# Statistics of the first two layer norms for half of the units moved from VectorE to ScalarE, in a Mamba and experts block

**Trace summary.** One profiled execution on the slowest core, in us unless ns is written; L12 is line 12 of the kernel. 1 busy time (PEld: TensorE's weight loads), 2 busy tenths in 40 slices (PEclk: granted clock), 3 DMA queues, 4 the chain that ended last, 5 costly groups with the idle time before them and its releaser, 6 DMA issues.

```text
span 105.3 us, 1996 instructions; the slowest of 8 cores (104.5 to 105.3 us)
## 1 busy us (share of the span) xinstructions
PE 91.5 (87%) x572; PEld 78.8 (75%) x572; DVE 83.5 (79%) x274; ACT 59.9 (57%) x138; POOL 62.6 (59%) x102
## 2 busy tenths in 40 slices
PE   0496599998998989998979989789999979999890
PEld 0393396886896669975659968679998979999880
DVE  5679978999999979964771759589569999999921
ACT  5100666577399650425859254658996748397620
POOL 5127738791297699999539413330967549669600
PEclk9999755589999999999999999999999999999999
DMA  2598997100000000000000000000000000000101
GB/s 48 125 287 232 276 284 278 58 0 0 0 6 3 3 0 0 0 3 0 6 0 0 0 0 0 0 6 0 0 0 0 0 3 6 0 0 0 55 1 50
DMA packets 3726, 4.56 MB, mean 43 GB/s; under 512 B 386, under 2 KB 3075, under 8 KB 3460
## 3 DMA queue, kind: packets, MB, share of 16 engines
q1 hardware_dynamic: 3572, 4.30, 14.1%
q10 hardware_dynamic: 144, 0.13, 0.4%
HBM read 4.17 MB, written 0.26 MB: 42 GB/s over the span
## 4 chain that ended last, share of the span: by engine, by line
PE 30%; DVE 29%; POOL 14%; issue 10%; ACT 6%; DMA 5%; POOLq 1%; SPq 1%; DVEq 0%
PE bank L233 29%; DVE cv L830 6%; DMA xin<-in_xin 5%; POOL late L1241 4%; DVE stats L789 3%; ACT bank L740 2%; DVE h L819 2%; POOL rstd L1116 2%; POOL pick_r L1101 2%; DVE late L1053 1%; DVE bank L951 1%; DVE yt L957 1%; POOLq L130 1%; DVE mv L794 1%; ACT combB L733 1%
## 5 line engine op out<-in xcount | busy, mean ns | idle before, releaser
L1241 POOL TENSOR_TENSOR late<-late,tbc 128x512 f32<-128x512 f32 x12 | 15.5, 1288 | 8.6 <-DVE tbc L1068 8.1
L233 PE MATMUL bank<-w_hi,wexp_hi 128*128 128x256 f32 x64 | 19.2, 300 | 0.0
L233 PE MATMUL bank<-w_lo,wexp_hi 128*128 128x256 f32 x64 | 18.0, 281 | 0.3 <-DVE w_lo L994 0.3
L233 PE MATMUL bank<-w_hi,wexp_lo 128*128 128x256 f32 x64 | 17.9, 279 | 0.0
L740 ACT ACTIVATE bank<-bank,b1e_half 128x256 f32<-128x256 f32 x32 | 12.8, 445 | 5.0 <-PE bank L233 4.8
L1053 DVE SCALAR_TENSOR_TENSOR late<-bank,vec,combB 128x256 f32<-128x256 f32 x32 | 13.6, 475 | 1.1 <-issue 1.1
L233 PEld LDWEIGHTS bank<-w_lo,wexp_hi 128*128 128x128 f32 x64 | 12.0, 188 | 0.5 <-DVE w_lo L994 0.5
L233 PEld LDWEIGHTS bank<-w_hi,wexp_hi 128*128 128x128 f32 x64 | 12.0, 188 | 0.3 <-issue 0.2
L233 PEld LDWEIGHTS bank<-w_hi,wexp_lo 128*128 128x128 f32 x64 | 12.1, 188 | 0.1
L1245 POOL TENSOR_TENSOR wexp_lo<-late,wexp_hi 128x512 fp32r<-128x512 f32 x8 | 10.3, 1290 | 2.8 <-ACT wexp_hi L745 2.8
L1116 POOL TENSOR_TENSOR rstd<-var_e,minus_half 128x2 f32<-128x2 f32 x14 | 10.2, 730 | 1.2
(11 more groups left out here) (205 smaller groups left out, 242.1 us busy)
## 6 DMA issues: line engine op xcount, KB each, us to landing
late<-in_moe_w1T SPq DMA_DIRECT2D x2, 1024.0 KB, 10.7
xin<-in_xin SPq DMA_DIRECT2D x4, 128.0 KB, 5.8
wp<-in_in_projT SPq DMA_DIRECT2D x1, 322.0 KB, 5.6
wmod<-in_wmod SPq DMA_DIRECT2D x1, 256.0 KB, 8.1
w1m<-in_mlp_w1T SPq DMA_DIRECT2D x1, 256.0 KB, 10.5
w2m<-in_mlp_w2T SPq DMA_DIRECT2D x1, 256.0 KB, 9.1
out<-xb SPq DMA_DIRECT2D x2, 128.0 KB, 2.1
wmod<-in_wmod ACTq DMA_DIRECT2D x1, 128.0 KB, 2.7
```

What stands on the lines that cost most here:

```text
L233: mm = lambda o, l, r, start, stop: pe.matmul(o, l, r, start=start, stop=stop, skip_group_check=True)
L1241: tt(acc[:, m_, :, :], acc[:, m_, :, :], gg[:, n % RG, :, :], ALU.add).then_inc(S["acc_added"], 1)
```

**Old kernel.**

- time, median of 3: 106.8 us (106.74 to 106.92)
- time of the profiled execution: 107.06 us
- its span on the slowest core: 105.3 us (cores 104.5 to 105.3)
- busy: PE / DVE / ACT / POOL: 91.5 / 83.5 / 59.9 / 62.6 us
- from 0 to 21 us: DVE / ACT busy: 16.93 / 8.42 us
- from 21 to 43 us: DVE / ACT busy: 20.76 / 13.40 us
- granted TensorE clock, 13 to 21 us: 0.50

**Task.**

```python
x = L0_attn_x                                   # (4, 1024, 128)
mod = (_silu(L0_c) @ L0_wmod).reshape(L0_c.shape[0], 6, 1, -1)
sa, ca, ga, sb, cb, gb = (mod[:, i] for i in range(6))
h = _layernorm(x, axis=-1) * (1 + ca) + sa      # first norm, eps 1e-5
# block: r = layernorm(h) * ln1_w + ln1_b       (second norm, of h)
#   z, xBC, dt = split(r @ in_proj_w.T); dt = softplus(dt + dt_bias)
#   xBC = silu(causal conv of 4 taps over xBC); state-space scan with A = -exp(A_log)
#   y = (y + xs * D) * silu(z), RMS norm, @ out_proj_w.T; h = h + y
#   h = h + mlp(layernorm(h)) with an exact gelu
x = x + ga * block(h)
h = _layernorm(x, axis=-1) * (1 + cb) + sb      # then 8 experts, the top 2 of each token weighted
x = x + gb * ffn(h)
```

**Change tried.** For the third and fourth unit in the order (0 and 3) both norms' statistics are made by ScalarE: a Copy scaled by -1/D whose accumulator gives minus the mean, then a Square with that as bias, whose accumulator gives the sum of squared deviations, for each chunk. The passes' outputs go to tiles that are written again later. `statx 0`, `statx 3` and the statistics in `h 0` and `h 3` leave VectorE. GpSimd scales the sum by 1/D and no longer makes `mshift` for these units. All four lists are new: the six `warm` matmuls at the head of TensorE's list become one before `logit 2`, copies of expert weights, dt steps, taps and GpSimd's steps move.

```diff
@@ -57,48 +57,47 @@
     "tensor": """
-        moda 0 6, warm 0 4, warm 1 0, warm 2 7, warm 3 7, warm 4 7, warm 5 7, rowp 0 1, tapw 0 3, n1T 1 2, modb
-        0 4, n1T 2 6, dtp 1 7, dtp 2 2, convx 2 3, convy 2 4, n1T 0 5, convp 2 6, dtp 0 0, n1T 3 2, convy 0 7,
-        convx 0 1, dtp 3 1, convx 1 6, btm 2 4, xtm 2 5, convp 0 0, convy 1 2, convp 1 3, g 2 7, cum 2 4, z 2 0,
...
+        moda 0 4, rowp 0 2, tapw 0 1, modb 0 7, n1T 1 5, n1T 2 2, dtp 1 1, dtp 2 0, convx 2 3, convy 2 5, convp
+        2 7, n1T 0 0, convx 0 1, convy 0 0, n1T 3 2, dtp 0 4, z 2 5, convx 1 6, dtp 3 4, convy 1 7, convp 0 3,
+        convp 1 4, cum 2 0, btm 2 0, seg 0 2, btm 0 1, xtm 2 3, xtm 0 5, g 2 1, btm 1 6, seg 1 0, convx 3 6, suf
...
     "scalar": """
-        loads 0, setup 0, n1 1, rows 0, u 1, n1 2, halo 0, u 2, hi 0, hi 1, n1 0, ew 0, tap3 2, u 0, n1 3, convp
-        2, u 3, xtanh 2, tap3 0, exps 1, ew 1, convp 0, tap3 1, btm 2, convp 1, hi 2, xtanh 0, ecs 2, z 2, btm
-        0, hi 3, hi 4, xtanh 1, btm 1, z 3, dec 0, decay 0, decay 1, tap3 3, xtanh 3, hi 5, squares 2, yzT 2,
...
+        loads 0, setup 0, rows 0, sx 0, sx 3, n1 1, n1 2, u 1, u 2, halo 0, sh 0, hi 0, hi 1, sh 3, tap3 2, n1
+        0, ew 0, n1 3, u 0, convp 2, tap3 0, hi 2, u 3, hi 3, xtanh 2, ew 1, hi 4, tap3 1, hi 5, exps 1, z 2, hi
+        6, xtanh 0, convp 0, ecs 2, convp 1, btm 2, xtanh 1, decay 0, btm 0, btm 1, dec 0, tap3 3, decay 1, z 3,
+        hi 7, ecs 3, xtanh 3, squares 2, yzT 2, convp 3, decay 2, decay 3, v 2, btm 3, gelus 1, gelu 0, gelu 1,
...
     "vector": """
-        setup 0, silu 0, statx 1, moda 0, cent 1, statx 2, h 1, cent 2, h 2, statx 0, taps 0, cent 0, statx 3, h
-        0, gains 0, dte 0, cent 3, dt 0, h 3, dt 1, dt 2, dt 3, dt 4, tap 6, chosen 0, tap 7, dt 5, tap 8, B 2,
-        dt 6, C 2, dt 7, x 2, dt 8, dte 1, dt 9, tap 0, dt 10, tap 1, dt 11, dt 13, dt 12, dt 14, tap 2, dt 15,
-        xdt 2, B 0, tap 3, gm 2, dt 16, B 1, dt 17, tap 4, dt 18, tap 5, dt 19, dt 20, dt 21, dt 22, dt 23, dt
-        24, dt 25, x 0, z 2, x 1, xdep 0, xdep 1, wt 0, tap 9, wt 1, tap 10, H0 0, tap 11, H 1, z 3, x 3, yt 2,
...
+        setup 0, silu 0, statx 1, moda 0, cent 1, statx 2, h 1, cent 2, chosen 0, h 2, taps 0, cent 0, cent 3, h
+        0, h 3, gains 0, dte 0, tap 6, tap 7, dt 0, tap 8, C 2, dt 1, dt 2, B 2, dt 3, tap 0, dt 4, tap 1, dt 5,
+        dt 6, dte 1, dt 7, x 2, dt 8, dt 9, tap 2, dt 10, tap 3, dt 11, dt 13, dt 12, dt 14, tap 4, dt 15, tap
+        5, dt 16, dt 17, B 0, x 0, dt 18, z 2, dt 19, B 1, dt 20, x 1, dt 21, dt 22, dt 23, gm 2, dt 24, dt 25,
+        xdt 2, wt 0, xdep 0, xdep 1, wt 1, tap 9, tap 10, z 3, H0 0, tap 11, H 1, x 3, yt 2, y 2, yz 2, B 3, C
+        3, x2 2, H 2, xdt 3, gm 3, n2 2, wt 2, wt 3, H 3, x4 2, yt 3, n4 2, y 3, yz 3, wlo 2, lg 2, top 2, comb
...
     "gpsimd": """
-        setup 0, rx 1, rx 2, rh 1, rh 2, rx 0, rh 0, rx 3, A 0, rh 3, w2m 0, lo 0, m1a 0, m1a 1, lo 1, behind 0,
-        rows 0, xde 0, behind 1, xde 1, Ddiag 0, dw 0, m1a 2, xb 0, pick 0, lo 2, Hd 0, m1a 3, xb 1, lo 3, wout
-        0, lo 4, ry 2, lo 5, Hd 1, r2 2, xde 2, Hd 2, q 2, lo 6, r4 2, lo 7, ry 3, r2 3, add 1, q 3, add 2, lull
...
+        setup 0, rx 1, rx 2, rh 1, rh 2, rx 0, rx 3, A 0, rh 0, rh 3, lo 0, Ddiag 0, lo 1, rows 0, m1a 0, m1a 1,
+        behind 0, behind 1, m1a 2, dw 0, xb 0, xde 0, pick 0, lo 2, xde 1, Hd 0, lo 3, wout 0, w2m 0, wo 0, m1a
+        3, ry 2, Hd 1, lo 4, r2 2, q 2, xde 2, Hd 2, lo 5, lo 6, lo 7, r4 2, ry 3, lull 2, r2 3, add 1, xb 1, q
...
@@ -165,6 +164,7 @@
 
 
         xin = sb("xin", [P, NU, CU, D]); stats = sb("stats", [P, 4, NU, CU, 6]); mv = sb("mv", [P, 4, NU, CU, 2])
+        negmean = sb("negmean", [P, 2, NU, CU]); ssd = sb("ssd", [P, 2, NU, CU])
         var_e = sb("var_e", [P, 5, NU, CU]); rstd = sb("rstd", [P, 5, NU, CU]); shift = sb("shift", [P, NU, CU]); mshift = sb("mshift", [P, NU, CU])
         cent = sb("cent", [P, NU, CU, D]); h = sb("h", [P, NU, CU, D]); n1_sb = cent
         up = sb("up", [P, HALO + PU * W]); um = sb("um", [P, HALO + MU * W])
@@ -209,6 +209,7 @@
         chunks = lambda u: slice(u * CU, (u + 1) * CU)
 
         nth = lambda u: FIRST.index(u) + 1
+        by_act = lambda u: FIRST.index(u) >= GROUP
         prefix = [u for u in FIRST if u < PU]
         assert [FIRST.index(u) for u in prefix] == [0, NU // GROUP] and prefix == [1, 0]
         cth = lambda u: CONV.index(u) + 1
@@ -594,7 +595,7 @@
         @block.scalar
         def _(act):
             f = act.activation
-            sets = [0]
+            sets, means = [0], [0]
 
             def load_set(func):
 
@@ -625,6 +626,25 @@
             def u_(u):
                 act.wait_ge(S["n1T_ps"], nth(u))
                 f(own(u), where["n1T", u][:, 0:W], ACT.Identity, bias=V["ln1b"], scale=V["ln1w"]).then_inc(S["u_ready"], 1)
+
+            def stats(src, junk, which, u, done):
+
+                for c in range(CU):
+                    m = f(junk[:, c, :], src[:, c, :], ACT.Copy, scale=-1.0 / D, accum_out=negmean[:, which, u, c:c + 1])
+                m.then_inc(S["mean_made"], 1)
+                means[0] += 1
+                act.wait_ge(S["mean_made"], means[0])
+                for c in range(CU):
+                    m = f(junk[:, c, :], src[:, c, :], ACT.Square, bias=negmean[:, which, u, c:c + 1], accum_out=ssd[:, which, u, c:c + 1])
+                m.then_inc(S[done], 1)
+
+            def sx(u):
+                act.wait_ge(x_loaded[u], 16)
+                stats(xin[:, u], h[:, u], 0, u, "sx_ready")
+
+            def sh(u):
+                act.wait_ge(S["h_ready"], nth(u))
+                stats(h[:, u], cent[:, u], 1, u, "sh_ready")
 
             def halo(u):
 
@@ -744,7 +764,7 @@
                 act.wait_ge(S["wexp0_loaded" if e < E // 2 else "wexp1_loaded"], 16)
                 f(wexp_hi[:, e, :], wexp[:, e, :], ACT.Copy).then_inc(S["wexp_hi_ready"], 1)
 
-            parts = dict(loads=loads_, rows=rows_, setup=setup, n1=n1, u=u_, halo=halo, tap3=tap3, convp=convp, ew=ew_, xtanh=xtanh, btm=btm, z=z,
+            parts = dict(loads=loads_, rows=rows_, setup=setup, n1=n1, u=u_, halo=halo, sx=sx, sh=sh, tap3=tap3, convp=convp, ew=ew_, xtanh=xtanh, btm=btm, z=z,
                          ecs=ecs_, decay=decay, dec=dec_, squares=squares, yzT=yzT, v=v_, gelu=gelu, w=w_, ex=ex_,
                          gelus=gelus, exps=exps, combT=combT, combB=combB, tanh=tanh, hi=hi)
             for part, at in order["scalar"]:
@@ -799,10 +819,16 @@
                 ln_stats(xin[:, u], 0, u, S["xa_mv"])
 
             def cent_(u):
-                dve.wait_ge(S["xa_mv"], nth(u))
+                if by_act(u):
+                    dve.wait_ge(S["sx_ready"], nth(u) - GROUP)
+                else:
+                    dve.wait_ge(S["xa_mv"], nth(u))
                 dve.wait_ge(S["moda_read"], 1)
                 for c in range(CU):
-                    m = stt(cent[:, u, c, :], xin[:, u, c, :], mv[:, 0, u, c, 0:1], ca1[:, :], ALU.subtract, ALU.mult)
+                    if by_act(u):
+                        m = stt(cent[:, u, c, :], xin[:, u, c, :], negmean[:, 0, u, c:c + 1], ca1[:, :], ALU.add, ALU.mult)
+                    else:
+                        m = stt(cent[:, u, c, :], xin[:, u, c, :], mv[:, 0, u, c, 0:1], ca1[:, :], ALU.subtract, ALU.mult)
                 m.then_inc(S["xa_cent"], 1)
 
             def taps(i):
@@ -818,8 +844,9 @@
                 for c in range(CU):
                     m = stt(h[:, u, c, :], cent[:, u, c, :], rstd[:, 0, u, c:c + 1], sa[:, :], ALU.mult, ALU.add)
                 m.then_inc(S["h_ready"], 1)
-                dve.wait_ge(S["h_ready"], nth(u))
-                ln_stats(h[:, u], 1, u, S["h_mv"])
+                if not by_act(u):
+                    dve.wait_ge(S["h_ready"], nth(u))
+                    ln_stats(h[:, u], 1, u, S["h_mv"])
 
             def tap(n):
                 u, k = divmod(n, HALO)
@@ -1109,8 +1136,8 @@
                 pool.wait_ge(S["A_exp"], 1)
                 ts(A_neg[:, :], A_neg[:, :], -1.0, None, ALU.mult).then_inc(S["A_ready"], 1)
 
-            def inv_sqrt(which, u, var, rstd_done):
-                ts(var_e[:, which, u, :], var, 1.0, LN_EPS, ALU.mult, ALU.add).then_inc(S["var_made"], 1)
+            def inv_sqrt(which, u, var, rstd_done, share=1.0):
+                ts(var_e[:, which, u, :], var, share, LN_EPS, ALU.mult, ALU.add).then_inc(S["var_made"], 1)
                 made[0] += 1
                 pool.wait_ge(S["var_made"], made[0])
                 tt(rstd[:, which, u, :], var_e[:, which, u, :], minus_half[:, :], ALU.pow).then_inc(rstd_done, 1)
@@ -1120,15 +1147,24 @@
                 inv_sqrt(which, u, mv[:, which, u, :, 1], rstd_done)
 
             def rx(u):
-                pool.wait_ge(S["xa_mv"], nth(u))
-                inv_sqrt(0, u, mv[:, 0, u, :, 1], S["xa_rstd"])
+                if by_act(u):
+                    pool.wait_ge(S["sx_ready"], nth(u) - GROUP)
```

(74 more changed lines are left out.)

**Outcome.** New time over old: 1.0657, so slower.

The kernel after takes 113.91 us (113.72 to 114.06), against 106.84 us (106.74 to 106.92) for the kernel before beside it: +7.07 us, ratio 1.0657, interval 1.0636 to 1.0677. It is slower, as forecast, by far more than forecast. In this and the other comparisons a ratio leaves out executions in which a whole die ran at a lower clock.

The account below looks back on a forecast made before the run. Up to about 37 us VectorE was taken to bound the kernel; its 3.0 us saved go to idleness, GpSimd's product starts 1 to 2 us late, partly recovered: +0.8 us, so 107.6 us, range 105.7 to 109.3.

Parts of the forecast that it names:

- VectorE loses 3.0 us of work.: VectorE's statistics: four pairs of statistics and aggregation, 0.49 + 0.25 us each, leave its list, 3.0 us in all.
- A ScalarE pass with an accumulator 0.40 us, 1.7 us for a norm of one unit.: ScalarE's added work: sixteen passes, estimated at 0.40 us per 128 columns, 6.8 us in all.
- ScalarE applies the second norm of the first unit (n1) near 12.5 us instead of 10.89.: ScalarE's front: behind statistics passes that wait for input until about 9 us, this norm begins near 12.5 us, not 10.89.
- ScalarE's first taps of unit 2 (tap3 2) end near 21 us, ew 0, which starts the dt steps, comes near 21.9, and VectorE rests 4 us.: Front: the taps end near 21 us, not 19.3; dt steps start near 21.9, not 18.22; VectorE idles some 4 us.
- The last dt step comes near 37 us instead of 34.89, GpSimd needs 0.6 us less from there to its product Hd for the first state, and Hd starts 1 to 2 us late.: From dt steps to GpSimd's product: last step near 37 us, not 34.89; GpSimd about 0.6 us shorter; product 1 to 2 us late.
- TensorE's denser stages and the later lists take back a part: +0.8 us: Behind GpSimd's product: TensorE and the later lists recover part of its 1 to 2 us delay, leaving +0.8 us overall.

**Why the prediction was wrong.**

**The main cause.** Predicted were 107.6 us (105.7 to 109.3); measured were 113.91, +7.07. The largest part, 3.5 us (2.7 to 4.2 by the two intervals), is TensorE at half clock behind idle stretches that the change opened. Thirteen matmuls whose results nothing reads, put into those stretches, brought the ratio to the kernel before from 1.0657 down to 1.0333 (1.0267 to 1.0400), with the clock at 0.997 or more on all cores of the profiled execution. On a core that kept its clock the whole span had grown by only 2.2 to 2.5 us (107.5 from 105.3 or 105.0); on the slowest, with two stretches at 1.2 GHz, by 6.7 (112.0 from 105.3). Of the 4.5 us between these two cores, 1.0 was there before the first dip (the taps of the prefix start at 29.07 for 28.03), 1.8 came from there to the scan's output (48.83 for 45.99), behind the first dip, and 1.7 from there to the experts' input (20.22 for 18.56 us), behind the second: 3.5 us, as the fillers say. Eight matmuls of the MLP took 3.57 us at the low clock and 1.97 at the full. The kernel's time is that of the slowest core, so it is enough that one core gets both dips.

**Another 1.9 us (1.1 to 2.6) are ScalarE's statistics.** In the kernel with the filled stretches and one TensorE step in its old place, giving all statistics back to VectorE brought the ratio from 1.0413 to 1.0239. In the old lists, the statistics moved alone cost more, 106.87 to 111.72 us: on a core at full clock the scan's output came 2.0 us late, and the slowest core was at half clock from 11 to 31 us.

**The rest, about 1.7 us by difference (7.07 - 3.5 - 1.9), is the new order of steps.** With the new lists and VectorE's statistics, cores at full clock spanned 106.3 to 106.7 us for about 105, and the kernel took 110.42 us in its profiled execution, with dips on three cores. Which steps of the new order cost this was not found. The parts do not add strictly, since the runs stood on different chips and each change moves the others' waits.

Step by step:

- *VectorE loses 3.0 us of work.* Its busy time fell only from 83.5 to 82.7 us, as other instructions grew beside the loss: those that apply the norms behind the scan went from 2.4 to 3.3 us.
- *A ScalarE pass with an accumulator 0.40 us, 1.7 us for a norm of one unit.* Close: the Copy passes repeat every 0.29 us and the Square passes every 0.40, and four passes of one norm of a unit fill 1.5 us (8.20 to 9.70 on the core at full clock).
- *ScalarE applies the second norm of the first unit (n1) near 12.5 us instead of 10.89.* It began at 11.0 to 12.7 us by core (12.72 on the slowest); the 12.5 is within that. The forecast had the inputs there at about 9 us on every core; on the slowest, ScalarE waited for the fourth unit's load until 11.21 (0.63 us idle), so that the arrival of inputs, off the path before, sets the front differently on each core. With TensorE's idle stretches filled, the first n1 on one core began at 10.25 with VectorE's statistics and at 13.04 with ScalarE's.
- *ScalarE's first taps of unit 2 (tap3 2) end near 21 us, ew 0, which starts the dt steps, comes near 21.9, and VectorE rests 4 us.* On the slowest core tap3 2 ended at 20.88 and ew 0 began at 21.55, with a rest of VectorE of 2.7 us; on the core at full clock 19.8 and 20.50, with a rest of 2.0. Right in kind; the rest was half to two thirds as long.
- *The last dt step comes near 37 us instead of 34.89, GpSimd needs 0.6 us less from there to its product Hd for the first state, and Hd starts 1 to 2 us late.* On the core at full clock the dt step came at 36.32 and Hd 0.9 us late (43.07 for 42.21; 1.3 against 41.80 on the same core before), with the 0.6 us saved; the scan's output there was 1.5 us late. On the slowest core, behind the first dip, they came at 39.17 and 45.91.
- ***Of that, "TensorE's denser stages and the later lists take back a part: +0.8 us".*** This step failed. The sum has no term for TensorE's clock and takes its later stages as denser. But moving the front later, with the old fillers of TensorE's list in other places, left it idle for 2.04 us ahead of the taps of the prefix, and for 0.86, 0.47, 1.08 and 0.75 us around the output projection and the norm ahead of the MLP of unit 2; behind the first the clock fell on four cores, behind the second on seven. (From 24 to 58 us the largest such wait of the kernel before is 0.66 us.) And between the scan's output and the experts' input (w of unit 2) the core at full clock lost 1.9 us more (18.56 for 16.63), and took back 1.2 only later (w to the end 42.95 for 44.14). Sum there: 1.5 + 1.9 - 1.2 = 2.2 us, the growth from 105.3 to 107.5.

The row of the granted clock before the change had a half-clock stretch too, from 13 to 21 us on the slowest core, and it cost nothing: another core without it spanned as long (105.2 us for 105.3), and with the six matmuls on ones taken out of the kernel before, this stretch was gone from all cores and the time was the same (106.95 us). That made the clock look harmless; behind 26 us, with TensorE's stages on the path, it was not. The Trainium skill, "TensorE: Matmul & The Clock Gate", section "What's actually happening", has the throttled state as the default, which activity releases. The trace agrees in kind: on one core the clock fell to 0.50 behind a stretch in which TensorE worked 1.17 of 3 us, and stayed where fillers made that 2.37. But on the core that spanned 107.5 us TensorE worked 1.16 of the same 3 us and the clock stayed at 1.00; what decides between the two was not found.

The two VectorE instructions that apply the norm ahead of the MLP of unit 2 (n2) took 699 and 882 ns with GpSimd's products beside them, where the kernel before, with GpSimd at rest, has 340 and 345. When another pair of products stood there they took 585 and 649 ns, and the time was the same. The Trainium skill, "SBUF — State Buffer", section "Who interferes with whom", says that VectorE in a mode with two ports contends with GpSimd, the later one waiting; the durations here fit in kind.

The loss of the six matmuls on ones at the head, which lay near as a reason for the clock, was excluded both ways: with them put back into the kernel after the time was 113.90 us (for 113.91 without them), and with them taken from the kernel before it was 106.95 us (ratio 1.0005).

**What to carry to other kernels.**

When a change moves work between engines, look for what it leaves of TensorE's continuity: an idle stretch ahead of a dense TensorE stage on the path can cost its own length and then, as here, half the clock for 3 to 4 us behind it. A matmul that nothing reads, put into the wait, is a cheap test of that: if the time falls although work was added, and the profile's clock row is whole again, the clock was the cause. An in-order list that takes on work for late inputs ahead of work for early ones ties the early chain to a load, and each core then starts when its own load lands.

**What was not expected of the hardware.**

- The same idle stretch dips the clock on some cores and not on others: ahead of the prefix's taps TensorE waited 1.7 to 2.1 us on all eight, and four of them lost the clock behind it, those that had waited less (1.67 to 1.82 us; the other four 2.04 to 2.06). So the length of that one wait does not decide. In the next stretch all but one did. The slowest core of eight gets both, so the mean clock (0.968) tells little of the loss.
- A lowered clock can persist while TensorE works: with the statistics moved in the old lists, one core stayed at 0.50 from 11 to 31 us, though TensorE was busy 17.07 of these 20 us (16.64 on a core that kept 1.00), and spanned 109.9 us beside 107.4.
- Six matmuls at the head of the list neither raised nor kept the clock for what follows: with them the kernel after had a half-clock stretch from 11 to 21 us on six of eight cores, without them on none, and the time was the same (113.90 and 113.91 us).
